# An LSTM over 256 steps: gates and tanh in PSUM in place of SBUF, and c kept halved

## The chip, the cores and the metric

The kernel runs on one core of a Trainium2 chip. The metric is device time in microseconds, the median of repeated executions of the whole program. TensorE (PE; its weight loads are shown as PEld) writes its sums to PSUM; ScalarE (ACT) and VectorE (DVE) read and write PSUM and SBUF; GpSimd (POOL) works here on SBUF only; SyncE (SP) issues the transfers.

## The reference

An LSTM over 8 sequences of 256 steps with 256 inputs and 256 hidden values, all in float32, is added to its own input:

```python
xW = einsum('ntd,dk->ntk', x, Wx) + b         # before the scan; x is (8, 256, 256)
def step(carry, xw_t):
    prev_h, prev_c = carry
    a = xw_t + prev_h @ Wh                    # 4 gates of 256
    i = sigmoid(a[:, :H]); f = sigmoid(a[:, H:2*H]); o = sigmoid(a[:, 2*H:3*H])
    g = tanh(a[:, 3*H:])
    next_c = f * prev_c + i * g
    next_h = o * tanh(next_c)
    return (next_h, next_c), next_h
out = x + all next_h                          # h starts from cond, c from 0
```

The steps depend on each other: step t needs the h of step t - 1.

## The kernel before

**Tiling.** Hidden values lie on the 128 partitions in two halves, c = 0 and 1 (the first and the second half below), the 8 sequences along the free axis. So each gate of each half is a tile of 128x8. g is computed by a sigmoid too: its weights, bias and projection are doubled ahead of the loop, and tanh(z) = 2 sigmoid(2z) - 1. The change's words call s that sigmoid of 2z.

**A time step, engine by engine.** The order on each engine is written out by hand, and semaphores tie the engines together.
- ScalarE copies the projected x of the step (with the bias) into six PSUM banks of `gates_ps`, on which TensorE then accumulates. These copies are the seeds: `early` (banks 0 to 2) and `late` (banks 3 to 5), L289.
- TensorE multiplies h with Wh (`recur`, L460; 64 matmuls written in the program, 128 in the profile). It waits for the first half of h, issues 32 of the 128 that need this half alone, waits for the second half of h, and goes on with f, i and g of the first half, f of the second; then it waits for the late seed and does i and g of the second half and both o. Each gate that is complete raises a semaphore. Last comes one projection matmul for a later block of steps (L493, two in the profile; it waits for a signal of GpSimd), and then the next step.
- ScalarE takes, in this order: f of the first half (`forget`, L296), its i and g in one instruction (`enter`, L300), f of the second half, the next step's early seed, i and g of the second half, tanh of the first half's c (`cell`, L308), o of both halves (`output`, L304), tanh of the second half's c, and the next step's late seed.
- VectorE takes f*c of the first half (`keep`, L377), the scan that makes its new c (`new_c`, L381), the same two for the second half, and then h = o * tanh(c) of each half (`hidden`, L389).

**The scan.** `tensor_tensor_scan` goes along 24 elements with state = by * state + add, three for each sequence. Before, by is (0, 2, i) and add is (s, -1, f*c), so that the state runs s, 2s - 1 = g, i*g + f*c; the third is the new c. i and s lie 22 elements apart there. In the first half c lies in the SBUF tile `states`, in the second in the PSUM bank `turn_ps`. f, o, tanh of c and both operands of the scans lie in SBUF.

**Beside the steps.** GpSimd copies h into `hist` each second step (L246), copies the next piece of Wx (L263) and, each sixteenth step, a turned block of x (L261). VectorE adds the bias to the projections each second step (L352), and turns blocks of x and h and adds x to h. SyncE loads x and stores the result.

**Ahead of the loop.** The first 20 steps are projected in eight groups, copied out by VectorE (L352) and ScalarE (L319). VectorE then clears the second half's c in `turn_ps` (L427) and doubles the g columns of Wh (L430); TensorE's loop needs that and the two first seeds.

Of the kernel before, what the change touches and what calls it, by code (L numbers as in the profile page):

```python
# [6 lines left out]
ALU = mybir.AluOpType  # L7
ACT = mybir.ActivationFunctionType


def lstm_residual_kernel(nc, x, cond, Wx, Wh, b, out):
    N, T, D = x.shape
    HID = cond.shape[1]
    P = 128
    U = 32
    NA = P // U
    NC = HID // P
    NM = 4 * NC
    I, F, O, G = range(4)
    BLOCK = P // N  # L20
# [16 lines left out]
    STEP = 2 * BANKS * N  # L37
    assert D == HID and NC == 2 and T % BLOCK == 0

    PLACE = {(F, 0): 0, (I, 0): 2, (G, 0): 3, (F, 1): 4, (I, 1): 6, (G, 1): 7, (O, 0): 8, (O, 1): 10}  # L40

    GAIN = {I: 1.0, F: 1.0, O: 1.0, G: 2.0}

# [8 lines left out]
    with ExitStack() as ctx:  # L52
        def sb(name, shape, dt=F32):
            return ctx.enter_context(nc.sbuf_tensor(name, shape, dt))
# [4 lines left out]
        def sem(name):  # L59
            return ctx.enter_context(nc.semaphore(name))  # L60
# [23 lines left out]
        xproj_first = sb("xproj_first", [P, FIRST, STEP])  # L84
        xproj = [sb(f"xproj{i}", [P, BLOCK, STEP]) for i in range(3)]
        h = sb("h", [P, NC, KEPT, N])
        f_gate = sb("f_gate", [P, NC, N])
        o_gate = sb("o_gate", [P, NC, N])

        scan = sb("scan", [P, NC, 2, 3 * N])  # L90

        states = sb("states", [P, 3 * N])
        tanh_c = sb("tanh_c", [P, NC, N])

        gates_ps = ctx.enter_context(nc.psum_tensor("gates_ps", [P, BANKS, 512], F32))
        proj_ps = pb("proj_ps")
# [2 lines left out]
        def place(t):  # L99
            return KEPT // BODY * (t % BODY)  # L100

        def preact(t, bank, count):
            at = N * place(t - 1)
            return gates_ps[:, bank, 0:2 * W].rearrange("p (g w) -> p g w", w=W)[:, 0:count, at:at + N]

        def scan_by(c):
            return scan[:, c, 0, :].rearrange("p (n e) -> p e n", e=3)

        def scan_add(c):
            return scan[:, c, 1, :].rearrange("p (n e) -> p e n", e=3)  # L110

        def i_and_g(c):
            flat = scan[:, c, :, :].rearrange("p k e -> p (k e)")
            return flat[:, 2:2 + 2 * (3 * N - 2)].rearrange("p (g e) -> p g e", g=2)[:, :, 0:3 * N - 2:3]

        def states_of(c):
            return (states[:, :], turn_ps[:, 512 - 3 * N:512])[c]

        def c_of(c):
            return states_of(c).rearrange("p (n e) -> p e n", e=3)[:, 2, :]  # L120

        def projected(t):
            if t < FIRST:
# [20 lines left out]
        last_ready = sem("last_ready")  # L144
        edges_set = sem("edges_set")
        ident_set = sem("ident_set")
        zeros_set = sem("zeros_set")
        bias_set = sem("bias_set")
        pads_set = sem("pads_set")
        wh_scaled = sem("wh_scaled")  # L150
# [124 lines left out]
        def _(act):  # L275
# [17 lines left out]

            def forget(t, c):
                act.wait_ge(f_done[c], t + 1)
                nc.scalar.activation(f_gate[:, c:c + 1, :], preact(t, 2 * c, 1), ACT.Sigmoid).then_inc(f_ready[c], 1)  # L296

            def enter(t, c):
                act.wait_ge(ig_done[c], t + 1)
                nc.scalar.activation(i_and_g(c), preact(t, 2 * c + 1, 2), ACT.Sigmoid).then_inc(scan_ready[c], 1)  # L300

            def output(t, c):
                act.wait_ge(o_done[c], t + 1)
                return nc.scalar.activation(o_gate[:, c:c + 1, :], preact(t, 4 + c, 1), ACT.Sigmoid)  # L304

            def cell(t, c):
                act.wait_ge(c_ready[c], t + 1)
                return nc.scalar.activation(tanh_c[:, c, :], c_of(c), ACT.Tanh)  # L308


            act.wait_ge(zeros_set, 1)
            nc.scalar.activation(o_gate[:, 0, :], states[:, 0:N], ACT.Sigmoid)
            act.wait_ge(bias_set, 2)
            act.wait_ge(pads_set, 3)
            for m in BY_ACT:
                q, c = divmod(m, NC)
                at = N * PLACE[q, c]
                act.wait_ge(piece_done, FIRST_ORDER.index(m) + 1)
                nc.scalar.activation(xproj_first[:, :, at:at + N],  # L319
                                     first_ps[m][:, 0:FIRST * N].rearrange("p (t n) -> p t n", n=N), ACT.Identity,  # L320
                                     bias=bias[:, m:m + 1], scale=GAIN[q]).then_inc(xproj_ready, NC)
            seed(0, early)
            seed(0, late).then_inc(seeded, 1)
            for t in range(T):
                forget(t, 0)
                enter(t, 0)
                forget(t, 1)
                if t + 1 < T:
                    seed(t + 1, early)
                enter(t, 1)  # L330
                cell(t, 0)
                output(t, 0).then_inc(factors_ready[0], 1)
                output(t, 1)
                cell(t, 1).then_inc(factors_ready[1], 1)
                if t + 1 < T:
                    seed(t + 1, late).then_inc(seeded, 1)
            act.wait_ge(last_ready, 1)
            act.dma_start(out[N // 2:N, T - REST:T, :], y_last[N // 2 * REST:N * REST, :]).then_inc(rows_stored, 16)
# [2 lines left out]
        def _(dve):  # L341
# [32 lines left out]
            def step(t):  # L374
                def keep(c):
                    dve.wait_ge(f_ready[c], t + 1)
                    nc.vector.tensor_tensor(scan_add(c)[:, 2, :], f_gate[:, c, :], c_of(c), ALU.mult).then_inc(scan_ready[c], 1)  # L377

                def new_c(c):
                    dve.wait_ge(scan_ready[c], 2 * (t + 1))  # L380
                    nc.vector.tensor_tensor_scan(states_of(c), scan[:, c, 0, :], scan[:, c, 1, :], 0.0, ALU.mult, ALU.add  # L381
                                                 ).then_inc(c_ready[c], 1)

                def hidden(c):
                    dve.wait_ge(factors_ready[c], t + 1)
                    if t % BODY == 0 and t > 0:

                        dve.wait_ge(hist_ready, t // BODY)
                    nc.vector.tensor_tensor(h[:, c, place(t), :], o_gate[:, c, :], tanh_c[:, c, :], ALU.mult  # L389
                                            ).then_inc(h_ready[c], 1)  # L390

                keep(0)
                new_c(0)
                keep(1)
                new_c(1)
                hidden(0)
                hidden(1)

            nc.vector.memset(states[:, :], 0.0).then_inc(zeros_set, 1)
            for c in range(NC):  # L400
                nc.vector.memset(scan_by(c)[:, 0, :], 0.0).then_inc(zeros_set, 1)
                nc.vector.memset(scan_by(c)[:, 1, :], 2.0).then_inc(zeros_set, 1)
                nc.vector.memset(scan_add(c)[:, 1, :], -1.0).then_inc(zeros_set, 1)
            nc.vector.memset(hist[:, :, :, :, :], 0.0).then_inc(zeros_set, 1)
            for lo, hi in ((0, place(-1)), (place(-1) + 1, KEPT)):
                nc.vector.memset(h[:, :, lo:hi, :], 0.0).then_inc(zeros_set, 1)
# [12 lines left out]
                                  turn_ps[:, H_AT:H_AT + NC * P].rearrange("p (c q i) -> p c q i", c=NC, q=NQ)  # L419
                                  ).then_inc(xT_set, 1)  # L420
            dve.wait_ge(bias_set, 2)
            dve.wait_ge(zeros_set, 10)
            dve.wait_ge(pads_set, 3)
            for m in BY_DVE:
                copy_proj(FIRST_ORDER.index(m) + 1, m, xproj_first, first_ps[m][:, 0:FIRST * N]).then_inc(xproj_ready, NC)
            dve.wait_ge(xT_set, 1)
            nc.vector.memset(states_of(1), 0.0).then_inc(zeros_set, 1)  # L427
            dve.wait_ge(zeros_set, 11)
            dve.wait_ge(wh_loaded, 16 * NC)
            nc.vector.tensor_scalar(wh[:, :, G * HID:4 * HID], wh[:, :, G * HID:4 * HID], 2.0, None, ALU.mult  # L430
                                    ).then_inc(wh_scaled, 1)
# [136 lines left out]
```

## Time and profile before

| | |
|---|---|
| median of 3 runs | 486.88 us (486.2 to 487.56) |
| the profiled execution's own time | 486.52 us |
| its span, first to last instruction | 484.4 us |
| busy share: PE, PEld | 97%, 85% |
| busy share: DVE, ACT, POOL | 66%, 69%, 27% |
| mean granted TensorE clock | 0.994 of full speed |

The span is shorter than the execution's time by what lies around the first and the last instruction. A busy share is a sum over the whole span: an engine can be at 97% and still wait in each step, since the ends of matmuls are modelled and overlap the waits.

### The profile page before, as it was taken

What the parts mean: (1) busy time and instruction counts of PE and PEld (TensorE: products, weight loads), DVE (VectorE), ACT (ScalarE), POOL (GpSimd) and SP (SyncE); (2) the same over time, 40 slices, a digit from 0 to 9 for tenths busy, and PEclk for the clock granted to TensorE, in tenths of its full rate; (3) what the DMA queues carried; (4) which work ended last, traced back from release to release, by engine and by line L of the source; (5) the groups of instructions that cost most, each with busy time, mean ns of one, the idle gap of its engine ahead of it and who ended that gap; (6) DMA issues with size and microseconds to landing.
All of it is one profiled execution on the core that took longest, in us unless ns stands there. A gap on an engine that the chain in (4) does not pass through costs nothing.

```text
span 484.4 us, 73427 instructions
## 1 busy us (share of the span) xinstructions
PE 471.4 (97%) x33339; PEld 409.9 (85%) x33339; DVE 318.8 (66%) x1734; ACT 332.0 (69%) x2565; POOL 129.2 (27%) x666
## 2 busy tenths in 40 slices
PE   7799999999999999999999999999999999999995
PEld 6688888888888888888888888888888888888884
DVE  1576766666666676766667666666766667676664
ACT  1576777777777777777777777776777777777674
POOL 5122222232222222222222222222222222222221
PEclk8999999999999999999999999999999999999999
DMA  6000010000000000000000000000000000000000
GB/s 200 9 10 13 11 16 14 10 10 10 9 12 9 10 10 11 9 10 10 11 10 10 11 8 10 10 10 11 10 10 9 10 9 8 11 0 10 11 5 15
DMA packets 41182, 7.16 MB, mean 15 GB/s; under 512 B 40124, under 2 KB 40620, under 8 KB 41132
## 3 DMA queue, kind: packets, MB, share of 16 engines
q1 hardware_dynamic: 40612, 5.07, 6.7%
q10 hardware_dynamic: 520, 1.66, 1.0%
q14 instruction: 48, 0.39, 0.3%
q8 instruction: 2, 0.03, 0.0%
HBM read 4.60 MB, written 2.10 MB: 14 GB/s over the span
## 4 chain that ended last, share of the span: by engine, by line
PE 90%; ACT 3%; DVE 2%; DMA 2%; issue 1%; POOL 0%; ACTq 0%; SPq 0%; POOLq 0%; DVEq 0%
PE gates_ps L460 69%; PE proj_ps L493 21%; DMA wx<-in_L_cond_Wx_dram 1%; DMA x_rows<-in_x_dram 1%; ACT tanh_c L308 1%; ACT f_gate L296 1%; DVE scan L377 1%; DVE h L389 1%; DVE states L381 1%; ACT scan L300 0%; ACT o_gate L304 0%; ACTq L276 0%; PE gates_ps L524 0%; ACT gates_ps L289 0%; ACT xproj_first L319 0%
## 5 line engine op out<-in xcount | busy, mean ns | idle before, releaser
L460 PEld LDWEIGHTS gates_ps<-h,wh 128*32 128x32 f32 x32768 | 323.5, 109 | 53.0 <-DVE h L389 49.7
L460 PE MATMUL gates_ps<-h,wh 128*32 128x32 f32 (+1 forms) x32768 | 352.1, 193 | 4.2 <-issue 1.5
L296 ACT ACTIVATE f_gate<-gates_ps 128x8 f32<-128x8 f32 x512 | 91.0, 178 | 130.3 <-PE gates_ps L460 130.3
L493 PE MATMUL proj_ps<-xT,wx_piece 128*128 128x128 f32 x512 | 125.0, 326 | 0.7 <-POOL signal L269 0.5
L263 POOL COPY wx_piece<-wx 128x128 f32<-128x128 f32 x256 | 78.1, 305 | 137.2 <-DVE h L389 136.3
L377 DVE TENSOR_TENSOR scan<-f_gate,states 128x8 f32<-128x8 f32 x256 | 45.7, 178 | 95.8 <-ACT f_gate L296 95.8
L300 ACT ACTIVATE scan<-gates_ps 128x16 f32<-128x16 f32 x512 | 99.0, 193 | 3.6 <-PE gates_ps L460 0.2
L389 DVE TENSOR_TENSOR h<-o_gate,tanh_c 128x8 f32<-128x8 f32 x512 | 85.9, 168 | 23.7 <-ACT o_gate L304 0.2
L289 ACT COPY gates_ps<-xproj 128x48 f32<-128x48 f32 x472 | 96.9, 205 | 0.0
L246 POOL COPY hist<-h 128x16 f32<-128x16 f32 x244 | 41.7, 201 | 197.0 <-DVE h L389 196.7
L493 PEld LDWEIGHTS proj_ps<-xT,wx_piece 128*128 128x128 f32 x512 | 76.1, 188 | 12.1 <-POOL signal L269 1.0
L381 DVE TENSOR_TENSOR_SCAN turn_ps<-scan 128x24 f32<-128x24 f32 x256 | 55.5, 217 | 21.4 <-ACT scan L300 0.3
L304 ACT ACTIVATE o_gate<-gates_ps 128x8 f32<-128x8 f32 x512 | 66.6, 168 | 0.0
L381 DVE TENSOR_TENSOR_SCAN states<-scan 128x24 f32<-128x24 f32 x256 | 53.8, 210 | 8.8
L352 DVE TENSOR_SCALAR xproj<-proj_ps,bias 128x128 f32<-128x128 f32 x128 | 57.6, 450 | 0.3 <-issue 0.3
L308 ACT ACTIVATE tanh_c<-states 128x8 f32<-128x8 f32 x256 | 54.4, 213 | 0.7 <-DVE states L381 0.3
L308 ACT ACTIVATE tanh_c<-turn_ps 128x8 f32<-128x8 f32 x256 | 45.5, 178 | 0.0
L377 DVE TENSOR_TENSOR scan<-f_gate,turn_ps 128x8 f32<-128x8 f32 x256 | 35.6, 139 | 0.0
L269 POOL MEMSET signal<- 1x1 f32 x128 | 11.4, 89 | 6.0 <-ACT xproj_first L319 6.0
L289 ACT COPY gates_ps<-xproj_first 128x48 f32<-128x48 f32 x40 | 8.1, 205 | 0.0
L365 DVE STREAM_TRANSPOSE h_rows<-hist 128x256 f32<-128x256 f32 x16 | 7.0, 439 | 0.0
L319 ACT ACTIVATE xproj_first<-gates_ps,bias 128x160 f32<-128x160 f32 x3 | 1.0, 392 | 8.7 <-PE gates_ps L524 8.7
(52 smaller groups left out, 58.4 us busy)
## 6 DMA issues: line engine op xcount, KB each, us to landing
rows<-in_x_dram SPq DMA_DIRECT2D x240, 8.0 KB, 1.7
out_dram<-rows SPq DMA_DIRECT2D x240, 8.0 KB
wx<-in_L_cond_Wx_dram ACTq DMA_DIRECT2D x2, 512.0 KB, 5.3
wh<-in_L_cond_Wh_dram ACTq DMA_DIRECT2D x1, 512.0 KB, 6.5
wh<-in_L_cond_Wh_dram SPq DMA_DIRECT2D x1, 512.0 KB, 4.6
rows<-in_x_dram SPq DMA_DIRECT2D x16, 2.0 KB
out_dram<-rows SPq DMA_DIRECT2D x16, 2.0 KB
rows<-in_x_dram SPq DMA_DIRECT2D x16, 6.0 KB
```

Of the source, the lines that this page charges most:

```text
L263: copied = nc.gpsimd.tensor_copy(wx_piece[t % BODY][:, :], wx[:, c, P * m:P * (m + 1)])
L289: return nc.scalar.copy(gates_ps[:, banks, 0:2 * W].rearrange("p r (g w) -> p r g w", w=W)[:, :, :, at:at + N], places[:, banks, :, :])
L296: nc.scalar.activation(f_gate[:, c:c + 1, :], preact(t, 2 * c, 1), ACT.Sigmoid).then_inc(f_ready[c], 1)
L300: nc.scalar.activation(i_and_g(c), preact(t, 2 * c + 1, 2), ACT.Sigmoid).then_inc(scan_ready[c], 1)
L304: return nc.scalar.activation(o_gate[:, c:c + 1, :], preact(t, 4 + c, 1), ACT.Sigmoid)
L308: return nc.scalar.activation(tanh_c[:, c, :], c_of(c), ACT.Tanh)
L352: return nc.vector.tensor_scalar(to, ps, GAIN[q], bias[:, m:m + 1], ALU.mult, ALU.add)
L377: nc.vector.tensor_tensor(scan_add(c)[:, 2, :], f_gate[:, c, :], c_of(c), ALU.mult).then_inc(scan_ready[c], 1)
L381: nc.vector.tensor_tensor_scan(states_of(c), scan[:, c, 0, :], scan[:, c, 1, :], 0.0, ALU.mult, ALU.add).then_inc(c_ready[c], 1)
L389: nc.vector.tensor_tensor(h[:, c, place(t), :], o_gate[:, c, :], tanh_c[:, c, :], ALU.mult).then_inc(h_ready[c], 1)
L460: last = nc.tensor.matmul(gates_ps[U * a:U * (a + 1), bank, at:at + N * (z1 - z0)], wh[:, c, col:col + U], h[:, c, z0:z1, :].rearrange("p ...
L493: last = nc.tensor.matmul(proj_ps[:, 0:P], wx_piece[s][:, :], xT[:, :, c, :], start=(c == 0), stop=(c == NC - 1), skip_group_check=True)
```

## The change

f and o of the first half, i and s of the second half, and tanh of the second half's c are written to PSUM, into columns of banks that are otherwise unused at that time; f and o of the second half, i and s of the first, and tanh of the first stay in SBUF. The scan now has by = (0, s, i) and add = (1, -0.5, f*c'), where c' is c/2: the state runs 1, s - 0.5 = g/2, i*g/2 + f*c' = c/2. So i and s are neighbours, for which g and i change places in the PSUM columns, and the tanh gets a scale of 2. In both halves each f*c and each h product has one operand in PSUM and one in SBUF, and the second half's scan has `by` in PSUM and `add` in SBUF. The late seed, which writes the bank that holds o of the first half, waits for the first half of h. Ahead of the loop the PSUM tiles are cleared after the last first projection, and the first seeds wait for all clears.

```diff
...
     assert D == HID and NC == 2 and T % BLOCK == 0
-    PLACE = {(F, 0): 0, (I, 0): 2, (G, 0): 3, (F, 1): 4, (I, 1): 6, (G, 1): 7, (O, 0): 8, (O, 1): 10}
+    PLACE = {(F, 0): 0, (G, 0): 2, (I, 0): 3, (F, 1): 4, (G, 1): 6, (I, 1): 7, (O, 0): 8, (O, 1): 10}
...
         h = sb("h", [P, NC, KEPT, N])
-        f_gate = sb("f_gate", [P, NC, N])
-        o_gate = sb("o_gate", [P, NC, N])
-        scan = sb("scan", [P, NC, 2, 3 * N])
-        states = sb("states", [P, 3 * N])
-        tanh_c = sb("tanh_c", [P, NC, N])
+        scan_by_first = sb("scan_by_first", [P, 3 * N])
+        scan_add = sb("scan_add", [P, NC, 3 * N])
+        states_first = sb("states_first", [P, 3 * N])
+        tanh_first = sb("tanh_first", [P, N])
+        f_second = sb("f_second", [P, N])
+        o_second = sb("o_second", [P, N])
...
             return gates_ps[:, bank, 0:2 * W].rearrange("p (g w) -> p g w", w=W)[:, 0:count, at:at + N]
-        def scan_by(c):
-            return scan[:, c, 0, :].rearrange("p (n e) -> p e n", e=3)
-        def scan_add(c):
-            return scan[:, c, 1, :].rearrange("p (n e) -> p e n", e=3)
-        def i_and_g(c):
-            flat = scan[:, c, :, :].rearrange("p k e -> p (k e)")
-            return flat[:, 2:2 + 2 * (3 * N - 2)].rearrange("p (g e) -> p g e", g=2)[:, :, 0:3 * N - 2:3]
-        def states_of(c):
-            return (states[:, :], turn_ps[:, 512 - 3 * N:512])[c]
+        PASS = 512 - 4 * N
+        by_second = gates_ps[:, 1, PASS:PASS + 3 * N]
+        states_second = turn_ps[:, PASS:PASS + 3 * N]
+        tanh_c = (tanh_first[:, :], turn_ps[:, PASS - N:PASS])
+        f_gate = (turn_ps[:, PASS - 2 * N:PASS - N], f_second[:, :])
+        o_gate = (gates_ps[:, 4, PASS:PASS + N], o_second[:, :])
+        scan_by = (scan_by_first[:, :], by_second)
+        states = (states_first[:, :], states_second)
+        def of_three(tile):
+            return tile.rearrange("p (n e) -> p e n", e=3)
         def c_of(c):
-            return states_of(c).rearrange("p (n e) -> p e n", e=3)[:, 2, :]
+            return of_three(states[c])[:, 2, :]
         def projected(t):
...
         zeros_set = sem("zeros_set")
+        ZEROS = 2 + 2 * NC + 3 + 2
...
                 act.wait_ge(f_done[c], t + 1)
-                nc.scalar.activation(f_gate[:, c:c + 1, :], preact(t, 2 * c, 1), ACT.Sigmoid).then_inc(f_ready[c], 1)
+                nc.scalar.activation(f_gate[c], preact(t, 2 * c, 1)[:, 0, :], ACT.Sigmoid).then_inc(f_ready[c], 1)
             def enter(t, c):
                 act.wait_ge(ig_done[c], t + 1)
-                nc.scalar.activation(i_and_g(c), preact(t, 2 * c + 1, 2), ACT.Sigmoid).then_inc(scan_ready[c], 1)
+                nc.scalar.activation(of_three(scan_by[c])[:, 1:3, :], preact(t, 2 * c + 1, 2), ACT.Sigmoid).then_inc(scan_ready[c], 1)
             def output(t, c):
                 act.wait_ge(o_done[c], t + 1)
-                return nc.scalar.activation(o_gate[:, c:c + 1, :], preact(t, 4 + c, 1), ACT.Sigmoid)
+                return nc.scalar.activation(o_gate[c], preact(t, 4 + c, 1)[:, 0, :], ACT.Sigmoid)
             def cell(t, c):
                 act.wait_ge(c_ready[c], t + 1)
-                return nc.scalar.activation(tanh_c[:, c, :], c_of(c), ACT.Tanh)
+                return nc.scalar.activation(tanh_c[c], c_of(c), ACT.Tanh, scale=2.0)
             act.wait_ge(zeros_set, 1)
-            nc.scalar.activation(o_gate[:, 0, :], states[:, 0:N], ACT.Sigmoid)
+            nc.scalar.activation(f_second[:, :], states_first[:, 0:N], ACT.Sigmoid)
...
                                      bias=bias[:, m:m + 1], scale=GAIN[q]).then_inc(xproj_ready, NC)
+            act.wait_ge(zeros_set, ZEROS)
             seed(0, early)
...
                 if t + 1 < T:
+                    act.wait_ge(h_ready[0], t + 2)
                     seed(t + 1, late).then_inc(seeded, 1)
...
                     dve.wait_ge(f_ready[c], t + 1)
-                    nc.vector.tensor_tensor(scan_add(c)[:, 2, :], f_gate[:, c, :], c_of(c), ALU.mult).then_inc(scan_ready[c], 1)
+                    nc.vector.tensor_tensor(of_three(scan_add[:, c, :])[:, 2, :], f_gate[c], c_of(c), ALU.mult).then_inc(scan_ready[c], 1)
                 def new_c(c):
                     dve.wait_ge(scan_ready[c], 2 * (t + 1))
-                    nc.vector.tensor_tensor_scan(states_of(c), scan[:, c, 0, :], scan[:, c, 1, :], 0.0, ALU.mult, ALU.add
+                    nc.vector.tensor_tensor_scan(states[c], scan_by[c], scan_add[:, c, :], 0.0, ALU.mult, ALU.add
...
                         dve.wait_ge(hist_ready, t // BODY)
-                    nc.vector.tensor_tensor(h[:, c, place(t), :], o_gate[:, c, :], tanh_c[:, c, :], ALU.mult
+                    nc.vector.tensor_tensor(h[:, c, place(t), :], o_gate[c], tanh_c[c], ALU.mult
...
                 hidden(1)
-            nc.vector.memset(states[:, :], 0.0).then_inc(zeros_set, 1)
-            for c in range(NC):
-                nc.vector.memset(scan_by(c)[:, 0, :], 0.0).then_inc(zeros_set, 1)
-                nc.vector.memset(scan_by(c)[:, 1, :], 2.0).then_inc(zeros_set, 1)
-                nc.vector.memset(scan_add(c)[:, 1, :], -1.0).then_inc(zeros_set, 1)
+            nc.vector.memset(states_first[:, :], 0.0).then_inc(zeros_set, 1)
+            nc.vector.memset(scan_by_first[:, :], 0.0).then_inc(zeros_set, 1)
+            for c in range(NC):
+                for e, value in enumerate((1.0, -0.5)):
+                    nc.vector.memset(of_three(scan_add[:, c, :])[:, e, :], value).then_inc(zeros_set, 1)
...
             dve.wait_ge(bias_set, 2)
-            dve.wait_ge(zeros_set, 10)
+            dve.wait_ge(zeros_set, ZEROS - 2)
...
             dve.wait_ge(xT_set, 1)
-            nc.vector.memset(states_of(1), 0.0).then_inc(zeros_set, 1)
-            dve.wait_ge(zeros_set, 11)
+            dve.wait_ge(xproj_ready, BLOCK)
+            for tile in (by_second, states_second):
+                nc.vector.memset(tile, 0.0).then_inc(zeros_set, 1)
+            dve.wait_ge(zeros_set, ZEROS)
...
```

## Rows read from the trace of the kernel before

**Rows 1.** The page, chain that ended last: share of the span by engine.

```profile
...
PE 90%; ACT 3%; DVE 2%; DMA 2%; issue 1%; POOL 0%; ACTq 0%; SPq 0%; POOLq 0%; DVEq 0%
...
```

**Rows 2.** Waits: who waited for what, us in total, times, longest.

```profile
...
ACT f_gate L296 <- PE gates_ps L460: 130.3, 256, 2.2
...
PEld gates_ps L460 <- DVE h L389: 49.7, 253, 0.4
...
```

**Rows 3.** Timeline of a regular step: start us, us, what, [idle before <-releaser].

```profile
...
22.52 1.26 PEld L460 LDWEIGHTS gates_ps<-h,wh 128*32 128x32 f32 x128 [0.19 <-DVE h L389]
...
23.13 0.18 ACT L296 ACTIVATE f_gate<-gates_ps 128x8 f32<-128x8 f32 x1 [0.49 <-PE gates_ps L460]
23.29 0.20 ACT L300 ACTIVATE scan<-gates_ps 128x16 f32<-128x16 f32 x1
23.34 0.17 DVE L377 TENSOR_TENSOR scan<-f_gate,states 128x8 f32<-128x8 f32 x1 [0.60 <-ACT f_gate L296]
...
23.54 0.21 DVE L381 TENSOR_TENSOR_SCAN states<-scan 128x24 f32<-128x24 f32 x1
...
23.79 0.21 ACT L308 ACTIVATE tanh_c<-states 128x8 f32<-128x8 f32 x1
23.83 0.30 PEld L493 LDWEIGHTS proj_ps<-xT,wx_piece 128*128 128x128 f32 x2
...
23.90 0.26 ACT L304 ACTIVATE o_gate<-gates_ps 128x8 f32<-128x8 f32 x2
24.09 0.43 DVE L389 TENSOR_TENSOR h<-o_gate,tanh_c 128x8 f32<-128x8 f32 x2
...
24.32 0.30 PEld L460 LDWEIGHTS gates_ps<-h,wh 128*32 128x32 f32 x25 [0.19 <-DVE h L389]
...
```

**Rows 4.** Timeline: a step whose projection matmuls started late.

```profile
...
191.60 0.09 POOL L269 MEMSET signal<- 1x1 f32 x1
...
191.74 0.30 PEld L493 LDWEIGHTS proj_ps<-xT,wx_piece 128*128 128x128 f32 x2 [0.31 <-POOL signal L269]
...
192.16 0.54 PEld L460 LDWEIGHTS gates_ps<-h,wh 128*32 128x32 f32 x52
...
```

**Rows 5.** Groups by shape: count, busy us, mean ns, idle before.

```profile
...
L289 ACT COPY gates_ps<-xproj 128x48 f32<-128x48 f32 x472 | 96.9, 205 | 0.0
...
L389 DVE TENSOR_TENSOR h<-o_gate,tanh_c 128x8 f32<-128x8 f32 x512 | 85.9, 168 | 23.7 <-ACT o_gate L304 0.2 <-ACT tanh_c L308 0.2
...
L308 ACT ACTIVATE tanh_c<-states 128x8 f32<-128x8 f32 x256 | 54.4, 213 | 0.7 <-DVE states L381 0.3
...
L377 DVE TENSOR_TENSOR scan<-f_gate,states 128x8 f32<-128x8 f32 x256 | 45.7, 178 | 95.8 <-ACT f_gate L296 95.8
L308 ACT ACTIVATE tanh_c<-turn_ps 128x8 f32<-128x8 f32 x256 | 45.5, 178 | 0.0
...
L377 DVE TENSOR_TENSOR scan<-f_gate,turn_ps 128x8 f32<-128x8 f32 x256 | 35.6, 139 | 0.0
...
L430 DVE TENSOR_SCALAR wh<-wh 128x512 f32<-128x512 f32 x1 | 0.4, 428 | 0.0
...
L415 DVE TENSOR_SCALAR h<-turn_ps 128x8 f32<-128x8 f32 x2 | 0.2, 154 | 0.0
...
L401 DVE MEMSET scan<- 128x8 f32 x2 | 0.1, 65 | 0.0
...
```

**Rows 6.** Timeline: a step in which GpSimd copies beside the first scan.

```profile
...
75.55 0.40 POOL L261 COPY xT<-xT_next 128x256 f32<-128x256 f32 x1
...
75.71 0.25 DVE L377 TENSOR_TENSOR scan<-f_gate,states 128x8 f32<-128x8 f32 x1 [0.24 <-ACT f_gate L296]
...
76.00 0.24 DVE L381 TENSOR_TENSOR_SCAN states<-scan 128x24 f32<-128x24 f32 x1
...
```

**Rows 7.** Timeline ahead of the first step.

```profile
...
14.81 0.33 ACT L289 COPY gates_ps<-xproj_first 128x48 f32<-128x48 f32 x2
...
```

## The prediction

> **What bounds the kernel now.** Read first the chain that ended last, by engine: TensorE has 90% of it [rows 1]. That alone would say that ScalarE and VectorE don't matter. The table of waits is read next, and it says otherwise: ahead of 253 of the 256 time steps TensorE's weight load stands idle for 49.7 us in all, until VectorE has written h [rows 2], 0.196 us each. So the loop is a ring: TensorE starts on h, ScalarE and VectorE turn its sums into the next h, and TensorE waits for that.
>
> The timeline of one regular step shows the ring [rows 3]. TensorE starts at 22.52 and again at 24.32. The first half's f gate starts at 23.13 and ends at 23.31; f*c runs 23.34 to 23.51; the scan that makes c starts at 23.54 and ends at 23.75; tanh follows at 23.79; the two o gates start at 23.90, 0.11 after the tanh; the product h starts at 24.09; its first half takes 0.168 [rows 5] and ends near 24.26; TensorE starts 0.06 later. Each hand-over between ScalarE and VectorE takes 0.03 to 0.04. Beside this path lie the same work for the second half and two projection matmuls of L493, which TensorE starts at 23.83 and which fill its wait.
>
> How much of the 0.196 us can go? Those two matmuls must drain first. One step shows TensorE with no wait for h at all: the signal of GpSimd for the projection came late, its weight load starts at 191.74, and the next L460 load follows at 192.16, without a wait for VectorE in its row [rows 4]. That is 0.42 from start to start, against 0.49 in the regular step (23.83 to 24.32), and an idle of 192.16 - (191.74 + 0.30) = 0.12. So 0.12 of each wait belongs to TensorE, and about 0.07 in a regular step is the chain's to win. The whole that can be won is 49.7 - 253 x 0.12 = 19.3 us.
>
> **What the edits do to the chain.** Per step the instructions stay the same in number: 10 on ScalarE, 6 on VectorE. Only where their operands lie changes.
>
> VectorE reads. f*c of the first half takes 178 ns with f and c in SBUF, and the same product of the second half, with c in PSUM, 139 [rows 5]. After the change every one of the four products has one operand in PSUM and one in SBUF. I take 139 for all: the first f*c saves 39, each h product 168 - 139 = 29. What the row doesn't show is PSUM as the first operand. Bound from the other side: a VectorE instruction on 8 elements with its one source in PSUM takes 154 (L415), one without a source 65 (L401) [rows 5], so a PSUM read is at most 89 dearer than none; if it came on top of the SBUF reads, the product would be 89 dearer. Range -39 to +89; I take -39, from the row of the same instruction.
>
> ScalarE writes. No row has PSUM as source and as destination. Tanh from SBUF to SBUF takes 213, from PSUM to SBUF 178 [rows 5], so reading PSUM saves 35. The seed copy, SBUF to PSUM, moves 48 elements in 205, 8 ns less than that tanh moves 8 in: with nothing allowed for the other 40 elements a PSUM write saves 8. In rows 3 the f gate has 8 elements in 0.18, i and g 16 in 0.20: at 0.02 per 8 elements the 40 would be 0.10, and the saving up to 108. I take 35, the size seen on the reading side; ends 8 and 108. A loss is excluded by the seed, which moves six times as much in less. It holds for f and o of the first half, i and s and tanh of the second.
>
> **The sum along the ring.**
> - f is out 0.035 sooner and f*c is 0.039 shorter, so f*c ends 0.07 sooner, at 23.44. But the scan also needs i and s of the first half, which start at 23.29 when TensorE has them, still go to SBUF and end at 23.49 [rows 3]. The scan can start at 23.52 in place of 23.54: only 0.02 of the 0.07 counts. i and s are late next.
> - The scan of the first half and its tanh keep their places and durations. A scale of 2 on that tanh is an immediate; I take it at nothing.
> - o of the first half starts behind the tanh as before and is 0.035 shorter. TensorE isn't late for it: the last o matmuls are out by the modelled end 23.90 and the first half's are some 16 of 128 instructions ahead of them.
> - h of the first half is 0.029 shorter.
> Together 0.02 + 0.035 + 0.029 = 0.084 per regular step, and only 0.07 can be used. TensorE itself becomes the bound: 1.31 to the projection, 0.42 for it, 1.73 a step against 1.80. The second half can't undo this. Its four instructions are i and s, scan, tanh and h; three get shorter, by 0.10 in all. h's second half now ends at 24.52 (24.09 + 0.43) and the weight loads that need it stand behind 32 of 128, some 0.33 into the step: with both ends moving, about 24.48 against 24.58.
>
> **What else is moved.** The late seed now waits for the first half of h. It starts at about the time TensorE restarts, takes 0.205 [rows 5], and TensorE asks for it ahead of the 65th of its 128 loads, some 0.65 into the step. Behind it in ScalarE's queue stands only the next f gate, for which ScalarE sits idle 130.3 us in 256 waits, 0.51 each [rows 2]: covered. If that cover were gone, the 0.2 would be on the path.
>
> Every sixteenth step is longer, because GpSimd copies for 0.40 while VectorE's f*c takes 0.25 in place of 0.17 and the scan 0.24 in place of 0.21 [rows 3, 6]. f*c, with one SBUF operand, should lose this; the scan of the first half keeps both in SBUF. The extra is 0.08 + 0.03 = 0.11 a time, so between 0 and 1.8 us of the gain is kept back in 16 such steps; I take 0.5. The Trainium skill ("SBUF — State Buffer", section "SBUF: two separate sides") says that a VectorE instruction with two SBUF inputs and a GpSimd one that reads SBUF exclude each other; the 0.25 agrees, and by that rule too the product is freed and the scan isn't.
>
> At the start VectorE now waits for the last first projection, clears two PSUM tiles and only then doubles the g weights (0.43, L430 [rows 5]), where the two seeds (0.33 [rows 7]) were last before. TensorE needs both. With about 0.15 for the clears that is at most 0.15 + 0.43 - 0.33 = 0.25 later; I take 0.3, once.
>
> Sum: 19.3 - 0.5 - 0.3 = 18.5 us. The profiled execution took 486.52 us (span 484.4), 0.36 under the median of 486.88. 486.5 - 18.5 = **468.0 us**.
>
> **A rule against it.** The second half's f*c is the row to hold on to: with an operand in PSUM it takes 139, without 178 [rows 5]. The Trainium skill ("Perfetto Trace Analysis", section "Optimizing Scalar/DVE Operations") puts VectorE's access at about 60 ns on SBUF and 125 on PSUM, and ScalarE's at 93 and 51. The second pair agrees in sign with the 35 of the tanh rows; the first says the opposite of the f*c rows. By it, an estimate from that page, f*c and h would each be 65 dearer and the time near 502 us.
>
> **The rivals.**
> 1. *VectorE pays for PSUM reads (slower).* The mechanism is a PSUM read that comes on top of the SBUF one, on f*c and h of the first half. At the bound of 89: f*c ends at 23.34 - 0.035 + 0.17 + 0.089 = 23.56, the scan starts 0.05 late, o saves 0.035, h loses 0.089: 0.10 a step, 256 x 0.10 = 26, 512 us. It decides from 0.035 a read on. For it: no row has PSUM as first operand. Against it: the 139. Chance 0.07.
> 2. *No change: TensorE binds already.* 90% of the chain is TensorE's [rows 1], and the 0.19 would be its drain. Then 486.5, plus 0.3. Against it the late step, with 0.12 and no wait for h [rows 4]. Chance 0.06.
> 3. *ScalarE gains little by writing PSUM, the rest holds.* With 8 in place of 35: 0.02 + 0.008 + 0.029 = 0.057 a step, 14.6 us: 472. If VectorE's products gain nothing either, 0.028 or less is left and 480. Chance 0.17.
> 4. *The 0.12 isn't a floor.* Then the chain sets the step and the whole 0.084 to 0.16 counts, 21.5 to 40 us; at 0.10, 461. Against it: the same 0.12 would have to be GpSimd's doing. Chance 0.08.
>
> **How the numbers follow.** Forecast 0.62, with its own range of 465.5 to 470: the floor read to 10 ns is worth 253 x 0.01 = 2.5 us either way. Rivals 0.07, 0.06, 0.17, 0.08. The range 463 to 476 holds the forecast, most of the third and a part of the fourth; outside are rivals 1 and 2 and the far ends. A measurement of this kernel tells about 0.3% (1.5 us) from no change. Faster by more: forecast, rival 3, rival 4, 0.87. Within: 0.06. Slower: 0.07.
>
> **What would show it.** In the profile after: the wait of the L460 load for h nearly gone from the table, regular steps at 1.72 to 1.73, load-to-load 0.42 from L493 to L460; f*c and h at about 139; f and o of the first half 0.14 and under; the first scan starting 0.03 after i and s end, not after f*c. Wrong would be f*c over 178, a wait of L460 for the seed, or steps of 1.73 with h still waited for.

## The result, and the profile after

The changed kernel takes 482.0 us (median of 6 runs, 481.12 to 483.69), the kernel before 487.18 beside it. The ratio is 0.9894, 95% interval 0.987 to 0.9918: 5.2 us or 1.1% faster. The forecast was 468.0, with a range of 463 to 476; the sign was right, the size 3.6 times too large. The profiled execution has a span of 480.4 us, 4.0 less than before: its time steps together are 5.3 us shorter, but TensorE's first one starts 1.2 us later, at 16.68 in place of 15.47.

The waits of the kernel after, as in [rows 2]:

```profile
...
PEld gates_ps L470 <- DVE h L397: 44.3, 252, 0.4
...
```

TensorE still waits for h in nearly every step: 44.3 us in place of 49.7. The difference, 5.4 us, accounts for the gain. It is 49.7/253 - 44.3/252 = 0.02 us a step, where the prediction had 0.07. So the ring is still what binds, and the durations are next. The groups by shape, as in [rows 5] (mean ns stands behind the busy time):

```profile
...
L309 ACT ACTIVATE o_second<-gates_ps 128x8 f32<-128x8 f32 x256 | 45.8, 179 | 0.0
L301 ACT ACTIVATE f_second<-gates_ps 128x8 f32<-128x8 f32 x256 | 45.5, 178 | 0.0
L385 DVE TENSOR_TENSOR scan_add<-turn_ps,states_first 128x8 f32<-128x8 f32 x256 | 43.2, 169 | 93.1 <-ACT turn_ps L301 93.1
...
L397 DVE TENSOR_TENSOR h<-gates_ps,tanh_first 128x8 f32<-128x8 f32 x256 | 42.7, 167 | 0.8 <-ACT gates_ps L309 0.2
L397 DVE TENSOR_TENSOR h<-o_second,turn_ps 128x8 f32<-128x8 f32 x256 | 41.9, 164 | 18.0 <-ACT turn_ps L313 0.5
...
L301 ACT ACTIVATE turn_ps<-gates_ps 128x8 f32<-128x8 f32 x256 | 41.5, 162 | 110.4 <-PE gates_ps L470 110.4
L313 ACT ACTIVATE turn_ps<-turn_ps 128x8 f32<-128x8 f32 x256 | 41.5, 162 | 0.0
L309 ACT ACTIVATE gates_ps<-gates_ps 128x8 f32<-128x8 f32 x256 | 40.8, 159 | 0.0
L385 DVE TENSOR_TENSOR scan_add<-f_second,turn_ps 128x8 f32<-128x8 f32 x256 | 35.7, 139 | 0.0
...
```

f of the first half does get shorter, 178 to 162 (f and o of the second half, still to SBUF, take 178 and 179). But f*c of the first half, which now has an operand in PSUM, takes 169 and not 139, and h takes 167 and 164. All three have one operand in PSUM and one in SBUF, exactly as the product that still takes 139. What sets that one apart is its place in VectorE's order: it has 0.0 idle before it, for its operands are there before VectorE is free. The timeline of a regular step, as in [rows 3]:

```profile
...
200.39 1.26 PEld L470 LDWEIGHTS gates_ps<-h,wh 128*32 128x32 f32 x128 [0.17 <-DVE h L397]
...
200.99 0.16 ACT L301 ACTIVATE turn_ps<-gates_ps 128x8 f32<-128x8 f32 x1 [0.42 <-PE gates_ps L470]
...
201.15 0.20 ACT L305 ACTIVATE scan_by_first<-gates_ps 128x16 f32<-128x16 f32 x1
201.18 0.17 DVE L385 TENSOR_TENSOR scan_add<-turn_ps,states_first 128x8 f32<-128x8 f32 x1 [0.22 <-ACT turn_ps L301]
...
201.39 0.21 DVE L389 TENSOR_TENSOR_SCAN states_first<-scan_by_first,scan_add 128x24 f32<-128x24 f32 x1
201.51 0.14 DVE L385 TENSOR_TENSOR scan_add<-f_second,turn_ps 128x8 f32<-128x8 f32 x1
...
201.63 0.21 ACT L313 ACTIVATE tanh_first<-states_first 128x8 f32<-128x8 f32 x1
201.69 0.30 PEld L503 LDWEIGHTS proj_ps<-xT,wx_piece 128*128 128x128 f32 x2
...
201.74 0.16 ACT L309 ACTIVATE gates_ps<-gates_ps 128x8 f32<-128x8 f32 x1
...
201.94 0.17 DVE L397 TENSOR_TENSOR h<-gates_ps,tanh_first 128x8 f32<-128x8 f32 x1
...
202.16 1.26 PEld L470 LDWEIGHTS gates_ps<-h,wh 128*32 128x32 f32 x128 [0.17 <-DVE h L397]
...
```

A step takes 1.77 (200.39 to 202.16), before 1.80 by the same view. The 139 belongs to a product that starts at 201.51, while the scan ahead of it still runs until 201.60. The other products start when a wait ends: f*c of the first half behind f (201.15), its h behind o (201.90). o of the first half starts at 201.74, 0.11 after a tanh that runs until 201.84, as in the kernel before; it too stood ready behind a running instruction. The 0.0 alone isn't the sign: tanh of the second half, which waits for its scan and starts at 201.98 while o of that half still runs until 202.03, has 0.0 as well, and yet its write to PSUM brings it from 178 [rows 5] to 162.

### The profile page after: what moved, and what is told of

It reads as the page before. It is cut to its first block, busy times and chain, and to the rows that moved or that the text cites. A ratio compares the mean times of both kernels' runs of the same rounds, so it can differ in the third digit from the quotient of the medians.

```text
span 480.4 us, 73444 instructions
## 1 busy us (share of the span) xinstructions
PE 468.6 (98%) x33339; PEld 411.7 (86%) x33339; DVE 321.6 (67%) x1734; ACT 345.8 (72%) x2565; POOL 129.4 (27%) x666
## 4 chain that ended last, share of the span: by engine, by line
PE 91%; ACT 2%; DVE 2%; issue 1%; DMA 1%; POOL 1%; ACTq 0%; POOLq 0%; DVEq 0%
PE gates_ps L470 69%; PE proj_ps L503 21%; DMA wx<-in_L_cond_Wx_dram 1%; PE gates_ps L534 1%; DVE states_first L389 1%; ACT tanh_first L313 1%; DVE h L397 1%; ACT turn_ps L301 1%; DVE scan_add L385 0%; ACTq L281 0%; PE turn_ps L534 0%; ACT gates_ps L309 0%; POOL xT L266 0%; PE proj_ps L534 0%; ACT gates_ps L305 0%
## 5 line engine op out<-in xcount | busy, mean ns | idle before, releaser
L470 PEld LDWEIGHTS gates_ps<-h,wh 128*32 128x32 f32 x32768 | 323.6, 109 | 48.4 <-DVE h L397 44.3
L385 DVE TENSOR_TENSOR scan_add<-turn_ps,states_first 128x8 f32<-128x8 f32 x256 | 43.2, 169 | 93.1 <-ACT turn_ps L301 93.1
L389 DVE TENSOR_TENSOR_SCAN turn_ps<-gates_ps,scan_add 128x24 f32<-128x24 f32 x256 | 55.2, 216 | 20.7 <-ACT gates_ps L305 0.3
L389 DVE TENSOR_TENSOR_SCAN states_first<-scan_by_first,scan_add 128x24 f32<-128x24 f32 x256 | 54.7, 214 | 8.7
L313 ACT ACTIVATE tanh_first<-states_first 128x8 f32<-128x8 f32 x256 | 54.4, 213 | 0.5 <-DVE states_first L389 0.2
L397 DVE TENSOR_TENSOR h<-o_second,turn_ps 128x8 f32<-128x8 f32 x256 | 41.9, 164 | 18.0 <-ACT turn_ps L313 0.5
L305 ACT ACTIVATE scan_by_first<-gates_ps 128x16 f32<-128x16 f32 x256 | 49.7, 194 | 0.0
L309 ACT ACTIVATE o_second<-gates_ps 128x8 f32<-128x8 f32 x256 | 45.8, 179 | 0.0
L305 ACT ACTIVATE gates_ps<-gates_ps 128x16 f32<-128x16 f32 x256 | 43.0, 168 | 3.6 <-PE gates_ps L470 0.2
L301 ACT ACTIVATE f_second<-gates_ps 128x8 f32<-128x8 f32 x256 | 45.5, 178 | 0.0
L397 DVE TENSOR_TENSOR h<-gates_ps,tanh_first 128x8 f32<-128x8 f32 x256 | 42.7, 167 | 0.8 <-ACT gates_ps L309 0.2
```

The lines of the kernel that those rows point to most:

```text
L301: nc.scalar.activation(f_gate[c], preact(t, 2 * c, 1)[:, 0, :], ACT.Sigmoid).then_inc(f_ready[c], 1)
L305: nc.scalar.activation(of_three(scan_by[c])[:, 1:3, :], preact(t, 2 * c + 1, 2), ACT.Sigmoid).then_inc(scan_ready[c], 1)
L309: return nc.scalar.activation(o_gate[c], preact(t, 4 + c, 1)[:, 0, :], ACT.Sigmoid)
L313: return nc.scalar.activation(tanh_c[c], c_of(c), ACT.Tanh, scale=2.0)
L385: nc.vector.tensor_tensor(of_three(scan_add[:, c, :])[:, 2, :], f_gate[c], c_of(c), ALU.mult).then_inc(scan_ready[c], 1)
L389: nc.vector.tensor_tensor_scan(states[c], scan_by[c], scan_add[:, c, :], 0.0, ALU.mult, ALU.add).then_inc(c_ready[c], 1)
```

## The experiments

Theory: an instruction that stood ready behind a running one of its engine shows a shorter duration than one that starts when a wait ends, whatever memory its operands lie in; the prediction compared one with the other. The expectations call this 'position'. Rival: PSUM operands are what is cheap, and something about this use of them (first operand, o, i and s) takes the gain back. The kernel before, run beside the experiments, took 486.1 to 487.3 us.

**c of the second half in SBUF.** From the kernel before:

```diff
...
+        states_two = sb("states_two", [P, 3 * N])
...
-            return (states[:, :], turn_ps[:, 512 - 3 * N:512])[c]
+            return (states[:, :], states_two[:, :])[c]
...
```

> The kernel before, with c of the second half in SBUF, so that its f*c reads two SBUF operands as the first half's does. Theory 'position': the 139 ns of the second half's f*c in the kernel before came from its place, right behind the running scan of the first half, and not from the PSUM operand: it stays at 139 (+-4). Rival 'memory' (the prediction's reading): it rises to the 172 to 178 of the first half's f*c. The tanh of the second half reads SBUF and takes 213 in place of 178 by both; h of the second half comes some 30 ns later and TensorE may wait for it: 487 to 495 us.

Measured: 489.73 us (one run). Its groups:

```profile
...
L309 ACT ACTIVATE tanh_c<-states_two 128x8 f32<-128x8 f32 x256 | 54.4, 212 | 0.3 <-DVE states_two L382 0.2
...
L378 DVE TENSOR_TENSOR scan<-f_gate,states 128x8 f32<-128x8 f32 x256 | 46.1, 180 | 91.0 <-ACT f_gate L297 90.9
L378 DVE TENSOR_TENSOR scan<-f_gate,states_two 128x8 f32<-128x8 f32 x256 | 37.8, 148 | 0.0
...
```

Both products now read SBUF alone; the first takes 180 after its wait, the second 148 behind the scan. These are means over all steps, and in some 28 of them f*c stands beside a copy of GpSimd and takes 0.20 and more (0.25 in [rows 6]). Nine steps in a row with no copy beside f*c, in the kernel before and then in this run:

```profile
...
L377 DVE TENSOR_TENSOR scan<-f_gate,states 128x8 f32<-128x8 f32 x9 | 1.5, 172 | 3.3 <-ACT f_gate L296 3.3
L377 DVE TENSOR_TENSOR scan<-f_gate,turn_ps 128x8 f32<-128x8 f32 x9 | 1.3, 140 | 0.0
...
```

```profile
...
L378 DVE TENSOR_TENSOR scan<-f_gate,states 128x8 f32<-128x8 f32 x9 | 1.5, 172 | 3.1 <-ACT f_gate L297 3.1
L378 DVE TENSOR_TENSOR scan<-f_gate,states_two 128x8 f32<-128x8 f32 x9 | 1.3, 146 | 0.0
...
```

So of the 39 ns that the prediction gave to PSUM, 26 belong to the place (172 against 146), 6 to GpSimd's copies in the mean of 178, and 6 or 7 to the memory (146 against 140). The 148 is 5 ns outside the expectation's +-4, but far from the rival's 172. The tanh is a different matter: 212 from SBUF, where the same instruction took 178 from PSUM [rows 5]. That 35 is real.

**Operands exchanged.** From the kernel after:

```diff
-                    ... tensor_tensor(of_three(scan_add[:, c, :])[:, 2, :], f_gate[c], c_of(c), ALU.mult)
+                    ... tensor_tensor(of_three(scan_add[:, c, :])[:, 2, :], c_of(c), f_gate[c], ALU.mult)
-                    ... tensor_tensor(h[:, c, place(t), :], o_gate[c], tanh_c[c], ALU.mult
+                    ... tensor_tensor(h[:, 0, place(t), :], tanh_c[0], o_gate[0], ALU.mult     # first half only
...
```

The first pair of lines holds for both halves: f*c of the second half then has its PSUM operand first.

> The kernel after, with the PSUM operand second and the SBUF operand first in the f*c and in the h of the first half. Theory 'position': nothing changes, f*c 169 and h 167, steps of 1772 ns, 482 us. Rival 'PSUM as first operand is dear': f*c falls to about 139 and the scan is then held by i and s, 11 ns earlier a step: 479.

Measured: 480.05 us, ratio 0.986 (0.9831 to 0.9889). f*c takes 167, h of the first half 163:

```profile
...
L385 DVE TENSOR_TENSOR scan_add<-states_first,turn_ps 128x8 f32<-128x8 f32 x256 | 42.7, 167 | 91.4 <-ACT turn_ps L301 91.4
...
L397 DVE TENSOR_TENSOR h<-tanh_first,gates_ps 128x8 f32<-128x8 f32 x256 | 41.8, 163 | 0.8 <-ACT gates_ps L309 0.2
...
```

The order is worth 2 to 4 ns, not 30; the rival with the first operand falls, and the theory was wrong in saying that nothing changes. The wait of TensorE falls from 44.3 to 42.8 us.

**f alone.** From the kernel before, f of the first half goes to PSUM, where f*c reads it, and nothing else changes:

```diff
...
+        def f_of(c):
+            return (turn_ps[:, 512 - 5 * N:512 - 4 * N], f_gate[:, 1, :])[c]
-                nc.scalar.activation(f_gate[:, c:c + 1, :], preact(t, 2 * c, 1), ACT.Sigmoid)
+                nc.scalar.activation(f_of(c), preact(t, 2 * c, 1)[:, 0, :], ACT.Sigmoid)
...
```

> The kernel before, with f of the first half alone written to PSUM. Theory: f falls from 178 to 162 and all of the gain of a regular step hangs on it, so steps of 1772 to 1776 ns and 482 to 483 us; the sixteen steps in which f*c met a GpSimd copy fall from 1825 to about 1775 too. Rival: the writes of o, i and s and tanh to PSUM carry half of the gain or more: 484.5 or above.

Measured: 481.78 us, ratio 0.9892 (0.9863 to 0.9921), the ratio of the whole change. The wait of TensorE is the same 44.3 us too:

```profile
...
PEld gates_ps L463 <- DVE h L392: 44.3, 252, 0.4
...
```

One edit, f to PSUM, carries all of the gain. The writes of i and s, o and tanh to PSUM, the halved c and the new scan together brought nothing that can be measured.

**o in SBUF, without the wait of the late seed.** From the kernel after:

```diff
-        o_gate = (gates_ps[:, 4, PASS:PASS + N], o_second[:, :])
+        o_gate = (o_first[:, :], o_second[:, :])
...
-                    act.wait_ge(h_ready[0], t + 2)
...
```

> The kernel after, with o of the first half in SBUF and without the wait of the late seed. Theory: o stands behind a running tanh, and its end is set by that tanh; its write to PSUM earns nothing: o stays at 159, steps at 1772, 482 us. Rival: the write to PSUM is worth the 16 ns that it is worth for f: steps of 1788, 486 us.

Measured: 482.37 us, ratio 0.9921 (0.9891 to 0.9951), which includes the 0.9894 of the kernel after. o takes 161 to SBUF, 159 to PSUM:

```profile
...
L310 ACT ACTIVATE o_first<-gates_ps 128x8 f32<-128x8 f32 x256 | 41.1, 161 | 0.0
...
```

Behind the tanh, o gains nothing from its destination. The added wait shows no cost either: TensorE's wait for h is 44.8 us without it, 44.3 with it.

**tanh to PSUM, o to SBUF.** From the kernel after, with the two destinations of the first half exchanged (`tanh_c = (gates_ps[:, 2, PASS:PASS + N], ...)`, o as above) and no wait of the late seed.

> The kernel after, with the destinations of the first half's tanh and o exchanged: the tanh goes to PSUM, o to SBUF, and the late seed waits for nothing. Theory A: the end of o follows the end of the tanh that it stands behind (65 ns after it in the kernels before and after), so a tanh that is 16 shorter brings o and h 16 sooner: steps near 1756, 478 us. Theory B: o's end follows its own start, 119 after that of the tanh, which reads SBUF as before: steps near 1771, 481 to 482.

Measured: 480.95 us, ratio 0.9871 (0.9815 to 0.9927). ScalarE's timeline:

```profile
...
200.32 0.18 ACT L313 ACTIVATE gates_ps<-states_first 128x8 f32<-128x8 f32 x1
200.44 0.16 ACT L309 ACTIVATE o_first<-gates_ps 128x8 f32<-128x8 f32 x1
...
```

The tanh is shorter by its write, 184 in place of 213, yet o starts 0.12 after it as before and ends no sooner. Theory A falls: what holds o is that 0.12, not the tanh's end. In one of the first steps of this run o comes later, 0.17 after the tanh:

```profile
...
23.56 0.18 ACT L313 ACTIVATE gates_ps<-states_first 128x8 f32<-128x8 f32 x1
23.73 0.18 ACT L309 ACTIVATE o_first<-gates_ps 128x8 f32<-128x8 f32 x1
...
```

There it takes 0.18 to SBUF, as f and o of the second half do, and not 0.16. The run with o back in PSUM, below, has such a step too.

**`by` of the first scan in PSUM.** From the kernel after, with `by_first = proj_ps[:, PASS:PASS + 3 * N]`, and waits that keep TensorE's projection and VectorE's copy off that bank.

> The kernel after, with `by` of the first half's scan in PSUM too (in the bank of the projection, which TensorE then writes only after that scan). Theory: regular steps stay at 1772, for f*c is the later of the scan's two sources; the steps in which GpSimd copies beside that scan (1880) lose their extra of some 105, as the 1825 steps did when f*c got a PSUM operand: 480.3 us. Rival: the scan isn't held by GpSimd but by something else of these steps, such as the late signal of the projection: 482.

Measured: 482.06 us, ratio 0.9909 (0.9881 to 0.9936): no gain shown. A regular step:

```profile
...
200.91 0.16 ACT L301 ACTIVATE turn_ps<-gates_ps 128x8 f32<-128x8 f32 x1 [0.42 <-PE gates_ps L471]
...
201.07 0.17 ACT L307 ACTIVATE proj_ps<-gates_ps 128x16 f32<-128x16 f32 x1
201.10 0.17 DVE L387 TENSOR_TENSOR scan_add<-turn_ps,states_first 128x8 f32<-128x8 f32 x1 [0.22 <-ACT turn_ps L301]
...
201.31 0.21 DVE L391 TENSOR_TENSOR_SCAN states_first<-proj_ps,scan_add 128x24 f32<-128x24 f32 x1
...
```

i and s are shorter by their write to PSUM and end at 201.24, f*c at 201.27, and the scan starts 0.40 after the start of f, as in the kernel after (200.99 to 201.39). So f*c holds the scan, and not i and s. A step with GpSimd's copies, as in [rows 6], in the kernel after (first fence) and here:

```profile
...
76.17 0.41 POOL L266 COPY xT<-xT_next 128x256 f32<-128x256 f32 x1
...
76.35 0.17 DVE L385 TENSOR_TENSOR scan_add<-turn_ps,states_first 128x8 f32<-128x8 f32 x1 [0.22 <-ACT turn_ps L301]
...
76.55 0.31 DVE L389 TENSOR_TENSOR_SCAN states_first<-scan_by_first,scan_add 128x24 f32<-128x24 f32 x1
...
77.43 0.47 PEld L470 LDWEIGHTS gates_ps<-h,wh 128*32 128x32 f32 x44 [0.24 <-DVE h L397]
...
```

```profile
...
76.74 0.21 DVE L391 TENSOR_TENSOR_SCAN states_first<-proj_ps,scan_add 128x24 f32<-128x24 f32 x1
...
76.93 0.09 POOL L274 MEMSET signal<- 1x1 f32 x1
...
77.14 0.30 PEld L505 LDWEIGHTS proj_ps<-xT,wx_piece 128*128 128x128 f32 x2
...
77.55 0.35 PEld L471 LDWEIGHTS gates_ps<-h,wh 128*32 128x32 f32 x32
...
```

After the change f*c is back at 0.17 beside GpSimd's copies, and the scan, with both sources in SBUF, takes 0.31. With one source in PSUM the scan takes 0.21 there too: so it was the copies. But then the step has no wait for h: its next load follows 0.41 after that of the projection, which GpSimd's signal releases late. The projection's load comes 0.12 after the signal's end (77.02 to 77.14), where it was 0.05 in the kernel before [rows 4]: the wait for the scan, which this run adds ahead of it, probably has a part in that. The step falls from 1.88 to 1.81 only, so in 14 such steps 0.9 of the expected 1.7 us could be left, which the time doesn't show. What `by` in PSUM would bring without that wait stays open.

**TensorE without its wait.** From the kernel after; h isn't the LSTM's here:

```diff
...
-                    dve.wait_ge(factors_ready[c], t + 1)
+                    dve.wait_ge(o_done[1], t + 1)          # all steps but the last
-                    ... tensor_tensor(h[:, c, place(t), :], o_gate[c], tanh_c[c], ALU.mult
+                    ... tensor_tensor(h[:, c, place(t), :], f_second[:, :], f_second[:, :], ALU.mult
...
```

> The kernel after, but h is made of a tile at hand as soon as TensorE has issued both o, without o, c or tanh of the step (all of these are still computed; h isn't the LSTM's): TensorE then hardly waits for h. It measures the floor that the prediction took from one late step. Theory: TensorE's own step is 1721 ns, 0.42 from L493's load to the next step's, and the time 468 to 471. Rival: the floor is lower, since in the late step something else held the load: steps of 1690 or less, below 463.

Measured: 466.73 us, ratio 0.9603 (0.9537 to 0.9669). Its timeline and its waits:

```profile
...
200.29 1.26 PEld L472 LDWEIGHTS gates_ps<-h,wh 128*32 128x32 f32 x128
...
201.59 0.30 PEld L505 LDWEIGHTS proj_ps<-xT,wx_piece 128*128 128x128 f32 x2
...
202.01 0.30 PEld L472 LDWEIGHTS gates_ps<-h,wh 128*32 128x32 f32 x25
...
```

```profile
...
PEld gates_ps L472 <- DVE h L398: 0.4, 1, 0.4
...
```

The step is 1.72, with 0.42 from the projection's load to the next. The floor that the prediction took from one late step [rows 4] holds for all, and the time, 1.3 us below the expected 468, agrees. Rival 4 of the prediction is out, and rival 2 with it: 20 us lay above TensorE's floor.

**All of it.** SBUF operand first in both f*c, tanh to PSUM, o to SBUF, no wait of the late seed, `by` in PSUM:

> The kernel after with what the runs point to: SBUF operand first in both f*c, tanh of the first half to PSUM and its o to SBUF, no wait of the late seed, `by` of the first scan in PSUM. By theory A of the tanh 476 to 477 us, by theory B 479 to 480.

Measured: 481.07 us, ratio 0.9894 (0.9832 to 0.9956): not better than the exchange of operands by itself, and above the 479 to 480 of theory B.

**c exchanged.** If o starts 0.12 after a tanh that reads SBUF, one that reads PSUM should let it go sooner. From the kernel after, c of the first half goes to PSUM and that of the second to SBUF, and, so that f*c keeps one operand in each memory, f goes back to SBUF:

```diff
-        states = (states_first[:, :], states_second)
+        states = (c_ps, states_first[:, :])                # c_ps: the old place of states_second
-        f_gate = (turn_ps[:, PASS - 2 * N:PASS - N], f_second[:, :])
+        f_gate = (f_first[:, :], f_second[:, :])
-        tanh_c = (tanh_first[:, :], turn_ps[:, PASS - N:PASS])
+        tanh_c = (gates_ps[:, 2, PASS:PASS + N], turn_ps[:, PASS - N:PASS])
-        o_gate = (gates_ps[:, 4, PASS:PASS + N], o_second[:, :])
+        o_gate = (o_first[:, :], o_second[:, :])
...
-                    act.wait_ge(h_ready[0], t + 2)
...
```

> From the kernel after: c of the first half goes to PSUM and c of the second half to SBUF; f of the first half goes back to SBUF, its tanh to PSUM and its o to SBUF, and the late seed waits for nothing. Theory B went on: ScalarE can take the next instruction 119 ns after the start of a tanh that reads SBUF, and some 75 after one that reads PSUM; o of the first half starts that much sooner, for 16 lost on f: steps near 1740 ns, 473 to 475 us. The second half's h comes some 35 later, which cost nothing in the run with c in SBUF. Rival: o isn't held by the reading side of the tanh: steps of 1785, 485 us.

Measured: 478.76 us, ratio 0.9831 (0.9783 to 0.988). ScalarE's timeline:

```profile
...
201.14 0.16 ACT L314 ACTIVATE gates_ps<-turn_ps 128x8 f32<-128x8 f32 x1
201.21 0.17 ACT L310 ACTIVATE o_first<-gates_ps 128x8 f32<-128x8 f32 x1
...
```

o starts 0.07 after the tanh, not 0.12, as theory B has it. But it takes 172 in place of 159, and so some 13 of the 45 ns are given back; the first scan, which now writes PSUM, takes 223 in place of 214, which is 9 more. So a step takes 1.76 and not 1.74, and the expected 473 to 475 was too good. The wait of TensorE falls to 40.9 us.

**The same with `by` in PSUM.**

> The kernel of x13 with `by` of the first scan in PSUM too. Regular steps as in x13; the steps with a GpSimd copy beside that scan lose some 60 each, 1 us in all: 472 to 474. Rival: the wait of the projection for that scan holds TensorE: equal to x13 or 1 to 2 us slower.

Measured: 479.34 us, ratio 0.9841 (0.9787 to 0.9896): equal, as its rival had it. It has the same added wait ahead of the projection as the run with `by` alone.

**The same with tanh to SBUF and o to PSUM,** and the kernel after beside it. From the run with c exchanged; h of the first half takes tanh as its first operand here, and the late seed waits again.

> The kernel of x13 with the destinations of the first half's tanh and o exchanged back: the tanh to SBUF, o to PSUM, and the late seed waits for h again. In x13, o of the first half starts 74 after a tanh that reads PSUM and takes 172 to SBUF; elsewhere a write of 8 elements to PSUM is 16 shorter. Theory: here, where o isn't held by the tanh ahead of it, the write to PSUM does pay: o 156 to 162, steps near 1746 to 1750, 475.5 to 477 us. Rival: o behind a tanh gains nothing from PSUM, as in the kernel after: steps at 1760, 478 to 479.

> The kernel after once more, on the chip of x15, for a comparison side by side: 481 to 483 us.

Measured: 478.39 us, ratio 0.983 (0.9803 to 0.9858), beside 480.86, ratio 0.9902 (0.9876 to 0.9928), for the kernel after. o takes 172 to PSUM, as it did to SBUF: the rival holds. For an o that stood ready behind the tanh the destination makes no difference, for either distance. One that comes later does gain. One of the first steps of this run:

```profile
...
24.04 0.17 ACT L314 ACTIVATE tanh_first<-turn_ps 128x8 f32<-128x8 f32 x1
24.21 0.16 ACT L310 ACTIVATE gates_ps<-gates_ps 128x8 f32<-128x8 f32 x1
...
```

At the same 0.17 behind the tanh, o takes 0.16 to PSUM, where it took 0.18 to SBUF in the run with tanh to PSUM.

## Why the prediction was wrong

- *The ring binds, TensorE waits for h, 0.12 of each wait is its own.* Right. The run without the wait has steps of 1.72 and 0.42 behind the projection's load.
- *VectorE's products at 139 with one operand in PSUM.* This is the step that failed first. f*c took 169 and h 167 and 164. The row was that of a product that stood ready behind a running scan; with both operands in SBUF the same product there took 148 (146 in steps with no copy beside it), and one after a wait 180 (172). The prediction's rows held the warning: 0.0 idle before the 139, 95.8 us before the 178 [rows 5], and 0.17 for that product in a regular step [rows 3]. A PSUM operand in place of an SBUF one is worth 1 to 9 ns here, so the 0.029 of h became 0.001 with o as the first operand, 0.005 with o as the second, and the 0.039 of f*c became 0.003 in a regular step (172 to 169).
- *ScalarE's writes to PSUM at 35.* Mis-sized for f, 178 to 162, or 16, inside the bounds of 8 and 108. For o the term was 0.035 and measured 0, below its lower bound of 8: o stands ready behind the tanh, 159 to PSUM, 161 to SBUF, and starts 0.11 to 0.12 after it in either case. The reading side, from which 35 was taken, is real: 213 against 178.
- *The first scan 0.02 earlier, held by i and s.* The size was right, about 0.02, but by luck. 16 ns come from f and 3 from f*c, and f*c still ends last: the run with `by` in PSUM ends i and s sooner, and the scan starts no sooner. The 0.05 of slack that the prediction saw behind f*c isn't there.
- *The sum.* 0.02 + 0.035 + 0.029 = 0.084 became 0.02 + 0 + 0.001, or 0.02. So the floor never came into play, and 5.4 us of wait went in place of 19.3.
- *What else is moved.* The wait of the late seed is free, as said (the run without it: 482.37). In the steps with GpSimd's copies f*c lost its extra, as said, but the scan's grew from 0.03 to 0.10, so such a step keeps its 0.11 (1.88 against 1.77): in 14 of them about 1.5 us, and not 0.5. Ahead of the loop the seeds start 0.29 after ScalarE's last projection, at 15.97, and TensorE's first wait ends with the doubling of the g weights: about the 0.3 that was taken.
- *The rule of the page.* The Trainium skill ("Perfetto Trace Analysis", section "Optimizing Scalar/DVE Operations") has VectorE dearer on PSUM, by 65 as an estimate from its two figures; the trace differs, 1 to 9 ns cheaper. The Trainium skill's next sentence there says that about half of an instruction's profiled latency, the one in which its write is acknowledged, overlaps with the next instruction; the product that starts 0.12 behind a scan of 0.21 agrees. It would have been a hint that the 139 and the 178 aren't alike.
- *The rivals.* The third was nearest in kind, at its far end: little from ScalarE's writes and nothing from VectorE's products, 480. It had 0.17, and its 480 lay outside the stated range.

## What to carry to other kernels

Before a duration from one place of a trace is used for another, look at what stands ahead of it on its engine: an instruction that stood ready behind a running one and one that starts when a wait ends are different measurements (139 to 160 against 167 to 180 for one product here). 0.0 idle before a row doesn't tell them apart by itself; its start and what it waits for do. A mean can also hold steps of another kind, as the 178 did. Price a move between memories only by rows that differ in nothing else. In a ring of short instructions look for what sets the start of the last one: here that was the source of the tanh ahead of o (0.12 or 0.07). The two kernels in which that tanh reads PSUM take 478.4 and 478.8 us, some 8 less than the kernel before, where f to PSUM alone gained 5.

## What was not expected of the hardware

- ScalarE lets the next instruction of 8 elements start 0.11 to 0.12 after one that reads SBUF and 0.07 after one that reads PSUM, whatever it writes (the first half's o behind its tanh).
- A ScalarE instruction of 8 elements that starts when a wait ends is 16 ns shorter to PSUM than to SBUF when it reads PSUM (178 to 162) and 29 when it reads SBUF (213 to 184), also where another one still runs ahead of it (tanh of the second half). For o, which stood ready behind the first half's tanh, it is nothing (159 against 161, 172 against 172). Why its start comes sooner but its duration grows from 159 to 172 when the tanh reads PSUM stays open.
- Beside GpSimd's copies the scan with two SBUF sources takes 0.31 in place of 0.21, with one source in PSUM 0.21. That it is held was expected; that it is held for 0.10, once f*c no longer is, was not.
